# Quantized FFN on 32 row tiles: y mixed three pairs ahead, its cast moved from VectorE to ScalarE, all mixing matrices kept on chip, scales merged, loops unrolled

### What does this kernel compute?

```python
# x (128, 32, 256) f32, cond (128,) ints below 200, weights (200, 32, 32), w1 (1024, 256), w2 (256, 1024)
def act_quant(x):                  # per row
    scale = 127.0 / clip(max(abs(x), axis=-1), 1e-5)
    return clip(round(x * scale), -128, 127) / scale
def weight_quant(w):               # per matrix, to -1, 0, 1
    scale = 1.0 / clip(mean(abs(w)), 1e-5)
    return clip(round(w * scale), -1, 1) / scale
y   = einsum('bct,bcd->bdt', x, weights[cond])
h   = act_quant(y) @ weight_quant(w1).T
g   = gelu(h)
out = x + act_quant(g) @ weight_quant(w2).T
```

### What was edited?

- TensorE mixes y three pairs ahead of the step that it stands in, in place of one pair ahead of the ups (`AHEAD = 3`).
- The cast of the turned integers moves from VectorE (`copy_pair`) to ScalarE (`cast_pair`), and the turned integers have four buffers in place of two.
- `mix` holds the matrices of all 32 tiles. Eight tiles are gathered on chip in place of six, the others come from DRAM in two rounds of loads without waiting for buffers; ScalarE clears three quarters of `mix`.
- The four scales of a pair of y and a pair of g lie side by side, and one product (`out_scales`) makes h's and the output's scales for both.
- `g_t` has eight buffers in place of four. The last tile but one is turned into `gt_ps` like the others.
- The loops are written out flat on all engines, outputs are stored four tiles at a time, and the steps of the first eight tiles stand in a new order.

```diff
-    DIRECT = 6
+    DIRECT = 8
+    LAG = 4
+    AHEAD = 3
+    GROUPS = 4
+    STEADY = 8
-        mix = [sb(f"mix{n}", [P, QUAD * P], F32) for n in range(2)]
+        mix = sb("mix", [P, TILES * P], F32)
-        y_turned = sb("y_turned", [P, 2, 2 * D], I16)
+        y_turned = sb("y_turned", [P, 4, 2 * D], I16)
-        g_t = sb("g_t", [P, RING, H], BF16)
+        g_t = sb("g_t", [P, 2 * RING, H], BF16)
...
 # DMA queue
+            sp.dma_start(mix_dram.rearrange("b c d -> b (c d)")[SPT * DIRECT:B, :],
+                         mix_samples[SPT * DIRECT:B, :]).then_inc(mix_stored, 16)
...
+            load_mix(0, DIRECT, 2 * DIRECT)
...
+            load_mix(1, 2 * DIRECT, TILES)
...
 # GpSimd
+            gather(range(0, DIRECT - 2))
...
+            gather(range(DIRECT - 2, DIRECT))
...
 # TensorE, from the fourth up on
             up(3)
+            mix_pair(3)
             turn_pair(2, 0)
             pe.wait_ge(w2_low_done, 1)
             turn(0)
             turn(1)
+            up(4)
+            mix_pair(4)
+            up(5)
             pe.wait_ge(w2_ready, 2)
+            down(0)
+            turn(2)
+            down(1)
+            up(6)
+            turn(3)
+            mix_pair(5)
+            down(2)
+            turn(4)
+            up(7)
+            down(3)
+            mix_pair(6)
+            turn(5)
+
+            for s in range(STEADY, TILES):
+                up(s)
+                down(s - LAG)
+                if s % 2 == 0 and s // 2 + AHEAD < TILES // 2:
+                    mix_pair(s // 2 + AHEAD)
+                turn(s - 2)
...
 # VectorE
             def pair_step(pair):
                 dve.wait_ge(y_max_done, pair + 1)
+                for e in range(2):
+                    ins = nc.vector.tensor_scalar(y_at(pair, unit, e, 1), y_at(pair, top, e, 1), EPS, INV_QMAX,
+                                                  ALU.max, ALU.mult)
+                ins.then_inc(y_step_done, 1)
-                    dve.wait_ge(y_turned_in, 16 * (pair + 1 - TURNED))
-                    nc.vector.tensor_copy(y_t[:, n, :], y_turned[:, n, :]).then_inc(y_t_ready, 1)
-            def tile_o_scale(s, k):
-                nc.vector.tensor_scalar(o_scale_of(s, k), g_max[:, k:k + 1], EPS, w2_unit[:, :],
-                                        ALU.max, ALU.mult).then_inc(o_scale_done, 1)
+            def out_scales(group, e=0, count=4):
+                nc.vector.tensor_tensor(y_at(group, out_scale, e, count), y_at(group, unit, e, count),
+                                        w_means[:, e:e + count], ALU.mult).then_inc(scales_ready, 1)
+            for s in range(STEADY, TILES - 1):
+                pair = s // 2 + AHEAD
+                result(s - LAG)
+                tile_max(s)
+                if s % 2 == 0 and pair < TILES // 2:
+                    pair_max(pair)
+                    tile_step(s)
+                    pair_step(pair)
+                    tile_inv(s)
+                    pair_inv(pair)
+                else:
+                    tile_step(s)
+                    tile_inv(s)
+                if s % 2 == 1:
+                    if pair < TILES // 2:
+                        out_scales(pair)
+                    else:
+                        out_scales(pair, 2, 2)
...
 # ScalarE
+            def cast_pair(pair):
+                act.wait_ge(y_turned_in[pair % 2], 16 * ((pair - TURNED) // 2 + 1))
+                act.wait_ge(h_ready, 2 * pair - 2)
+                nc.scalar.activation(y_t[:, pair % 2, :], y_turned[:, pair % 4, :], ACT.Copy).then_inc(y_t_act, 1)
+            act.wait_ge(zeros_ready, 3)
+            for n in range(1, TILES // DIRECT):
+                ins = nc.scalar.activation(mix[:, n * DIRECT * P:(n + 1) * DIRECT * P], mix[:, 0:DIRECT * P], ACT.Copy)
+            ins.then_inc(mix_cleared, 1)
...
+            gelu(2)
+            gelu(3)
+            copy_turned(0)
+            round_pair(3)
             act.wait_ge(w2_t_ps, 2)
             signs(w2_t[:, :, P:D], o_ps[:, :].bitcast(F16).rearrange("p (k t) -> p k t", k=HK)).then_inc(w2_ready, 1)
+            gelu(4)
+            copy_turned(1)
+            gelu(5)
+            cast_pair(3)
+            round_pair(4)
+            copy_turned(2)
+            gelu(6)
+            copy_turned(3)
+            round_pair(5)
+            copy_turned(4)
+            cast_pair(4)
+            gelu(7)
+            round_pair(6)
+            copy_turned(5)
+            for s in range(STEADY, TILES, 2):
+                gelu(s)
+                copy_turned(s - 2)
+                if s // 2 + 1 < TILES // 2:
+                    cast_pair(s // 2 + 1)
+                gelu(s + 1)
+                if s // 2 + AHEAD < TILES // 2:
+                    round_pair(s // 2 + AHEAD)
+                copy_turned(s - 1)
+            copy_turned(TILES - 2)
```

More of the change, by code:

```diff
@@ L138, in adaln_ffn @@
         x_first = sem("x_first")
-        x_in = sem("x_in")
+        x_in = [sem(f"x_in{n}") for n in range(QUADS)]
         cond_in, cond_col_in = sem("cond_in"), sem("cond_col_in")
@@ L142, in adaln_ffn @@
         samples_in = sem("samples_in")
-        first_stored, mix_stored = sem("first_stored"), sem("mix_stored")
-        mix_in = [sem(f"mix_in_{name}") for name in ("even", "odd")]
+        mix_stored = sem("mix_stored")
+        mix_in = [sem(f"mix_in_{name}") for name in ("first", "rest")]
+        mix_cleared = sem("mix_cleared")
         mix_ready_dve, mix_ready_act = sem("mix_ready_dve"), sem("mix_ready_act")
@@ L172, in adaln_ffn @@
         y_int_ready = sem("y_int_ready")
-        y_turned_in = sem("y_turned_in")
+        y_turned_in = [sem(f"y_turned_in{n}") for n in range(2)]
         turn_issued = sem("turn_issued")
-        y_t_ready = sem("y_t_ready")
+        y_t_dve, y_t_act = sem("y_t_dve"), sem("y_t_act")
         h_ready = sem("h_ready")
@@ L193, in spread_views, with y_at, g_at, sums_of @@
         def spread_views(pair, j):
-            n, part = pair // 2, pair % 2
             rows = mix_rows[C * j:C * j + C, 2 * pair * C:(2 * pair + 2) * C].rearrange("c (k d) -> c k d", k=2)
-            diag = mix[n][C * j:C * j + C, :].rearrange("c (k p) -> c k p", k=QUAD)
-            return rows, diag[:, 2 * part:2 * part + 2, C * j:C * j + C]
+            diag = mix[C * j:C * j + C, :].rearrange("c (k p) -> c k p", k=TILES)
+            return rows, diag[:, 2 * pair:2 * pair + 2, C * j:C * j + C]
+        def y_at(pair, scales, e=0, count=2):
+            at = 4 * (pair % GROUPS) + e
+            return scales[:, at:at + count]
+        def g_at(tile, scales):
+            at = 4 * ((tile // 2 + AHEAD) % GROUPS) + 2 + tile % 2
+            return scales[:, at:at + 1]
         o_of = [o_ps, yt_ps[:, :].bitcast(F32)]
+        x_tiles = x_all[:, :].rearrange("p (n t) -> p n t", n=TILES)
         last_sums = [y_ps, h_ps[0][:, 0:HALF], h_ps[0][:, HALF:H], h_ps[1][:, 0:HALF]]
+        def sums_of(s):
+            return last_sums[s - TILES] if s >= TILES - len(last_sums) else o_of[s % 2]
         def w1_bank(n):
@@ L228, in load_mix @@
                 for j in range(SPT):
[L229 to L244, removed]
+                    rows = mix_dram.rearrange("(n j) c d -> j c n d", j=SPT)[j][:, first:end, :]
@@ L246, in turn_pair @@
+                    diag = mix[C * j:C * j + C, :].rearrange("c (k p) -> c k p", k=TILES)
+                    sp.dma_start(diag[:, first:end, C * j:C * j + C], rows).then_inc(mix_in[part], 16)
+            def turn_pair(pair):
                 sp.wait_ge(y_int_ready, pair + 1 - TURNED)
+                if pair >= TURNED + 4:
+                    sp.wait_ge(y_t_act, pair - 3 - TURNED)
                 sp.wait_ge(y_int_ready, pair + 1 - TURNED)
                 sp.sem_inc(turn_issued, 1)
-                sp.dma_start_transpose(y_turned[:, n, :].rearrange("p (c q) -> p c q", q=P),
-                                       y_int[:, n, :]).then_inc(y_turned_in, 16)
@@ L298, in _ @@
[L298 to L307, removed]
+            load_x(0, 2, QUAD)
@@ new lines, in _ @@
+            load_x(3, 3 * QUAD, 4 * QUAD)
+            load_mix(1, 2 * DIRECT, TILES)
+            turn_pair(3)
+            turn_pair(4)
+            load_x(4, 4 * QUAD, 5 * QUAD)
+            turn_pair(5)
+            turn_pair(6)
+            for tile in range(STEADY, TILES - QUAD, 2):
+                pair, quad = tile // 2 + AHEAD, tile // QUAD
+                if tile % QUAD == 0 and quad >= 3:
+                    store(QUAD * (quad - 3), QUAD)
+                if tile % QUAD == 2 and quad + 3 < QUADS:
+                    load_x(quad + 3, QUAD * (quad + 3), QUAD * (quad + 4))
+                if pair < TILES // 2:
+                    turn_pair(pair)
@@ L310, in _ @@
+            store(TILES - 16, QUAD)
+            store(TILES - 12, QUAD)
+            for first, count in ((TILES - 8, 2), (TILES - 6, 2), (TILES - 4, 2), (TILES - 2, 1), (TILES - 1, 1)):
+                store(first, count)
+            sp.wait_ge(stored, 16 * (QUADS - 2 + 5))
```

(182 more changed lines are left out.)

319 lines of the change are left out of this document (111 added, 208 removed).

### What did one profiled run look like?

One profiled execution on the slowest core, in us unless ns is written; L12 is line 12 of the kernel. 1 busy time (PEld: TensorE's weight loads), 2 busy tenths in 40 slices (PEclk: granted clock), 3 DMA queues, 4 the chain that ended last, 5 costly groups with the idle time before them and its releaser, 6 DMA issues.

```text
span 106.9 us, 2653 instructions
## 1 busy us (share of the span) xinstructions
PE 95.3 (89%) x773; PEld 67.7 (63%) x773; DVE 92.6 (87%) x270; ACT 83.4 (78%) x112; POOL 46.1 (43%) x56
## 2 busy tenths in 40 slices
PE   4975685969799999999999999999999999798990
PEld 1433363646567777777777777776777776566770
DVE  5267879899699998998999999989999999599981
ACT  4026979398898988989797979797979797996710
POOL 6577706542525352625262525352535344435400
PEclk9999999999999999999999999999999999999999
DMA  0997465555713854275328343843314140403025
GB/s 11 305 300 242 161 232 172 156 140 112 227 24 76 269 61 118 52 192 174 101 51 272 88 104 77 234 128 76 94 53 108 39 122 25 135 12 107 0 98 196
DMA packets 21731, 13.75 MB, mean 129 GB/s; under 512 B 11668, under 2 KB 20980, under 8 KB 21724
## 3 DMA queue, kind: packets, MB, share of 16 engines
q1 hardware_dynamic: 21244, 13.05, 43.3%
q0 software_dynamic: 336, 0.62, 1.8%
q10 hardware_dynamic: 144, 0.00, 0.1%
HBM read 7.34 MB, written 4.62 MB: 112 GB/s over the span
## 4 chain that ended last, share of the span: by engine, by line
PE 49%; DMA 12%; DVE 9%; issue 8%; ACT 7%; POOL 7%; SPq 3%; POOLq 1%; ACTq 0%; DVEq 0%
PE h_ps L417 15%; PE gt_ps L442 8%; PE y_ps L406 8%; PE yt_ps L458 7%; PE o_ps L458 7%; POOL mix_rows L334 6%; DMA mix_samples<-in_cond_w,cond_col 5%; DMA mix<-mix_dram 3%; ACT g L798 3%; ACT g_t L807 3%; PE h_ps L458 3%; DVE g_max L593 2%; DMA y_turned<-y_int 2%; DMA mix_dram<-mix_samples 2%; PE h_ps L476 2%
## 5 line engine op out<-in xcount | busy, mean ns | idle before, releaser
L356 POOL TENSOR_SCALAR g_mag<-g,g_inv 128x1024 f32<-128x1024 f32 x31 | 34.7, 1119 | 46.5 <-DVE g_inv L611 46.5
L593 DVE TENSOR_REDUCE g_max<-g 128x1 f32<-128x1024 f32 x32 | 38.8, 1212 | 0.8 <-ACT g L798 0.7
L798 ACT ACTIVATE g<-h_ps,h_scale 128x1024 f32<-128x1024 f32 x32 | 36.0, 1125 | 0.6 <-PE h_ps L417 0.6
L417 PE MATMUL h_ps<-w_t,y_t 128*128 128x512 bf16 x128 | 32.9, 379 | 0.6 <-ACT w_t L826 0.6
L807 ACT ACTIVATE g_t<-gt_ps 128x1024 bf16<-128x1024 f16 x29 | 29.8, 1028 | 2.7 <-PE gt_ps L442 2.4
L406 PE MATMUL y_ps<-x_all,mix 128*128 (+1 forms) x64 | 17.0, 387 | 3.0 <-ACT mix L821 1.1
L442 PE MATMUL gt_ps<-ident,g_mag 128*128 128x128 f16 x240 | 18.3, 219 | 1.2 <-ACT g_t L807 0.6
L442 PEld LDWEIGHTS gt_ps<-ident,g_mag 128*128 128x128 f16 x240 | 15.7, 98 | 4.1 <-POOL g_mag L356 1.8
L417 PEld LDWEIGHTS h_ps<-w_t,y_t 128*128 128x128 bf16 x128 | 11.2, 98 | 8.5 <-ACT w_t L826 0.8
L782 ACT ACTIVATE y_int<-y_ps,y_inv 128x256 int16<-128x256 f32 x26 | 10.9, 470 | 6.0 <-DVE y_inv L575 6.0
L458 PE MATMUL yt_ps<-w_t,g_t 128*128 128x256 bf16 x112 | 14.5, 273 | 0.0
(11 more groups left out here) (79 smaller groups left out, 72.2 us busy)
## 6 DMA issues: line engine op xcount, KB each, us to landing
out<-x_all SPq DMA_DIRECT2D x15, 256.0 KB, 2.2
x_all<-in_x SPq DMA_DIRECT2D x7, 512.0 KB, 3.6
w_in<-in_w SPq DMA_DIRECT2D x2, 512.0 KB, 4.4
w_in<-in_w SPq DMA_DIRECT2D x4, 256.0 KB, 3.3
x_all<-in_x SPq DMA_DIRECT2D x2, 256.0 KB, 4.9
mix_dram<-mix_samples SPq DMA_DIRECT2D x1, 384.0 KB, 2.9
mix<-mix_dram SPq DMA_DIRECT2D x24, 16.0 KB, 1.7
out<-x_all SPq DMA_DIRECT2D x2, 128.0 KB, 1.9
```

The costliest lines, as they stand in the source:

```text
L356: nc.gpsimd.tensor_scalar(g_mag[:, k, :], g[:, k, :], g_inv[:, k:k + 1], MAGIC, ALU.mult, ALU.add).then_inc(g_mag_ready, 1)
L417: ins = nc.tensor.matmul(h_ps[k % 2][:, n * HALF:(n + 1) * HALF], y_t[:, k // 2, (k % 2) * D + c * P:(k % 2) * D + (c + 1) * P], w1_t[:, c ...
L593: nc.vector.tensor_reduce(g_max[:, k:k + 1], g[:, k, :], AX.X, ALU.max, apply_absolute_value=True).then_inc(g_max_done, 1)
L798: nc.scalar.activation(g[:, k, :], h_ps[k % 2][:, :], ACT.Gelu_apprx_tanh, scale=h_scale[:, k:k + 1]).then_inc(g_ready, 1)
```

### How long did it take before?

| what | before |
|---|---|
| time, median of 3 runs | 108.69 us (108.53 to 109.48) |
| time of the profiled execution | 108.67 us |
| its span | 106.9 us |
| TensorE, VectorE, ScalarE, GpSimd busy | 95.3, 92.6, 83.4, 46.1 us |
| mean of one gelu, one copy of a turned tile, one round of 256 values on ScalarE | 1125, 1028, 470 ns |
| start of the up of tile 5, of tile 31 on TensorE | 28.88, 97.07 us |
| start of the gelu of tile 8, of tile 31 on ScalarE | 37.98, 98.19 us |

### Faster or slower?

Run time stayed within half a per cent, up by 0.43%.

| what | before | after |
|---|---|---|
| time, median of 20 runs each | 108.75 us (108.53 to 110.16) | 109.31 us (108.91 to 110.01) |
| ratio to before | | 1.0043 (1.0023 to 1.0062) |
| time of the profiled execution, and its span | 108.67, 106.9 us | 109.49, 107.3 us |
| TensorE, VectorE, ScalarE, GpSimd busy | 95.3, 92.6, 83.4, 46.1 us | 95.8, 87.1, 92.8, 48.2 us |
| median span of the executions at full clock | 107.0 us | 106.9 us |

So the kernel became a little slower. They already hold the main part of the outcome: the median spans are the same to 0.1 us, and what lies between span and time grew by 0.57 us.

A forecast was written before the change was run, and what follows sets the result against it. The prediction took TensorE to bound the kernel from 29 us on, with ScalarE the limit during the fill, so only gaps could shorten. Of up to 2.7 us gained it took 1.9, giving 106.8 us, range 105.1 to 109.2.

The forecast's parts named there:

- TensorE bounds the steady stretch at 5.22 us a pair: TensorE from 29 to 88 us: two ups, downs, turns and one mix take 5.22 us a pair; none goes away.
- ScalarE comes to 5.15 us a pair: ScalarE, per pair: about 4.6 us of overlapped work plus an estimated 0.55 for the cast, just below TensorE's 5.22.
- The feared case: ScalarE with its waits limits 12 pairs at 5.5 us, about 110 us total; slower by over 1% had chance 0.14.
- the mix of pair 4 no longer waits until 27.2 us: Fill: with all of pair 3 gathered and spread on chip, the DRAM matrix loads this mix awaits start earlier.
- the waits near the end go: End: mixing three pairs ahead removes the last y cast's 1.23 us wait for its DMA transpose.
- while the pipeline fills ScalarE is the limit: Fill: ScalarE's steps set the pace, leading to the last gelu at 95.5 us against 98.19, up to 2.7 us gained.
- the gelu of tile 8 comes at 37.6 us: ScalarE in the fill: this gelu estimated at 37.6 us against 37.98 before, with one mix less to follow.
- 1.9 us of gain remain: Whole kernel: of up to 2.7 us gained at the last gelu, 1.9 us was taken, allowing for remaining ScalarE gaps.

### Why was the prediction wrong?

The forecast was 106.8 us; the kernel took 109.31 us against 108.75 before (ratio 1.0043). The main cause of that outcome: writing the loops out flat costs 0.57 us between the span and the time of an execution, which no row of a trace shows. Time minus span was 1.76 us before and 2.33 after, and 2.32 for the kernel before with nothing but its loops made flat, which took 110.24 us. Inside the span the change came out even (medians 107.0 and 106.9 us), where 1.9 us less was forecast: what it won was eaten by new waits in the fill and by the end.

- That TensorE bounds the steady stretch at 5.22 us a pair and keeps all its work there: right. It is 5.23 after, and stays 5.23 with three quarters of ScalarE's cast left out.
- That ScalarE comes to 5.15 us a pair, just below TensorE: right as far as shown. The cast adds 0.52 us where 0.55 was estimated, ScalarE is busy 99% of that stretch, and the pair keeps TensorE's 5.23 us. The feared case, ScalarE as the limit, did not come; leaving out three quarters of the cast took the time from 109.31 to 108.80 us, all of it outside the steady pairs.
- That the mix of pair 4 no longer waits until 27.2 us: right, it starts at 25.40. That the waits near the end go: mostly right. Between the ups of tiles 10 and 31 the traces give 1.3 us; TensorE waited 0.65 and 0.57 us at two turns there before, and 0.45 at one after.
- That while the pipeline fills ScalarE is the limit and the gelu of tile 8 comes at 37.6 us: this is the step that failed. It came at 40.48, 2.9 us late. From it to the last gelu the forecast had 57.9 us and the trace has 57.4, so the last gelu started at 97.90 us, not at 95.5, and of the 2.7 us that the forecast hoped for there 0.3 were left. The forecast added up ScalarE's operations as if it never waited. It waited 0.74 us for the first DMA transpose and 0.97 and 0.65 us for inverses of pairs mixed ahead, 2.4 of the 2.9 us. The transpose was queued behind a load and its wait in an in-order queue, and a cast that waits on ScalarE holds up the copy and the round behind it. TensorE waited 0.97 us for the cast and 0.69 for the copy. With the transpose moved forward alone the median span fell by 0.15 us, with one mix moved ahead of one turn by 0.3; even with all three repairs below the gelu of tile 8 came at 39.38 us, behind a round that waited 1.23 us for its inverse, and with three quarters of each cast left out it came at 39.90, after waits of 0.96 and 0.97 us for inverses.
- That 1.9 us of gain remain: the sum left out the end. The last tile but one lost its own bank, so the last two turns wait for copies; with that bank given back alone the kernel took 108.73 us, 0.6 less. The diff showed it, and the rows of the end were there to be priced.
- The sum also took span for time. The 0.57 us outside the span stood in no term of it.

With the transpose moved forward, the mix moved ahead and the bank given back, all three together, the kernel took 108.14 us, ratio 0.9938 (0.9913 to 0.9963), in a span of 105.9 us. Span by span that is 1.1 us below before; the flat programs take half of it back.

What stays open: why flat programs cost this time, since the trace ends where it begins. Flatness is not all of it: with the casts moved to VectorE, time minus span was 2.58 us, 0.25 more, in a program as flat. Open too is whether the 0.5 us that the flat kernel before also lost inside its span comes from the flat form, as its executions are few; if it does, the new kernel pays it as well, and its other parts won as much. And no run took away the waits for inverses in the fill, so what they cost the time is not shown. Looped programs with the new schedule were not tried.

### What carries over to other kernels?

Compare time minus span as well as span: a change that lengthens the programs can lose outside the trace what it wins inside. Price the fill and the end step by step, each engine and the DMA queue in its own order with its waits, because an engine at 99% in the steady stretch may cost nothing there, while one waiting instruction in its order holds up the others in the fill. When a diff removes a special case at the end, such as a second bank for the last tile but one, read what it hid.

### What did the runs show of the hardware?

- Flat programs: 0.59 us more between span and time, 2.32 us (2.30 to 2.37) against 1.73, with nothing but the loops changed, and 6 packets of instructions within the span in place of 3. The Trainium skill (Runtime: NRT & Kernel Launch, Instruction fetch mechanics) says that the sequencer streams long programs by itself, that crossing a block is mostly hidden, and that stalls at branches to code not yet fetched are one reason to unroll fully. These runs show no gain from unrolling: with the loops made flat the span was no shorter (107.4 us against 106.9), and the 0.59 us came on top.
- A cast of 128x512 int16 to bf16 on VectorE takes 0.28 to 0.29 us, but 1.04 and 0.92 us when it starts inside GpSimd's scaling of g: both ended about 0.15 us after GpSimd's instruction (31.39 against 31.23, 40.31 against 40.16). A cast that started at 44.89 us, just before GpSimd's at 44.93, kept its 0.29 us, and GpSimd's took 1.24 in place of 1.12. The Trainium skill (SBUF — State Buffer, Who interferes with whom) says that VectorE's fast two-port forms of copy and cast and a GpSimd instruction share one pair of ports and that the later one is blocked until the first ends. The trace agrees for casts that start later; the GpSimd instruction that started later lost only 0.12 us.
- The granted clock can dip once near the start. In the profiled execution of the flat kernel before it is 1.00 up to 9 us, 0.77 from 9 to 10, 0.50 from 10 to 12, 0.53 from 12 to 13 and 1.00 again from 13 on, so about 3.4 us at 1.2 GHz in place of 2.4, where the kernel before has 1.00 throughout. A mix there took 2.05 us in place of 1.10, and the first up starts 1.0 us later, at 14.66 against 13.65 us. TensorE had been at work from 1.35 us on; its longest pause, 1.16 us, ended just before the dip, but the kernel before has one of 1.13 us at the same place and no dip. What sets it off is not shown. A window across its end (us, us; busy us and instructions of PE, PEld, DVE, ACT, POOL; granted clock; DMA share; GB/s):

```profile
11.00:15.00 4.00, 3.36 (x26) 2.29 (x25) 2.94 (x10) 2.82 (x7) 1.65 (x2) 0.76 0.50 149
```
- The DMA transpose lands in 2.4 us by its median, and in up to 4.6 us in the kernel after, where the one issued at 35.86 us followed a load of 512 KB issued at 32.47. That the load is the cause is not shown. Three pairs ahead that no longer reaches TensorE in the steady stretch; one pair ahead it cost 1.07 us once, in the flat kernel before, where one landed in 4.5 us.
